# A memory phase written out turn by turn, and six first norms moved into the last MLP

## The chip, the cores and the metric

The kernel runs on one core of a Trainium2 chip. The metric is the device time of one execution in microseconds (us); three executions of the kernel before took 3708.88, 3715.40 and 3718.25 us, so the median is 3715.4 us. Five engines work side by side, each on its own list of instructions in a fixed order: TensorE (PE, with its weight loads as PEld), VectorE (DVE), ScalarE (ACT), GpSimd (POOL) and SyncE (SP, which here only starts transfers). They meet at semaphores: an instruction waits until a counter has reached a value, and counts another one up when it is done.

## What is computed

A small vision transformer over 64 images (197 tokens of width 128, four layers of attention and MLP) ends in a layer norm with weight and bias. Its tokens are joined with 32 text tokens to 229 per image, and pass a block with a fast-weight memory and one with 16 experts. What the change touches, cut from the reference:

```python
h = norm(h, norm_w, norm_b)                       # last line of the transformer: the "first norm"
h = concatenate([h, txt], axis=1)                 # 64 x 229 x 128
x = layernorm(h)                                  # the "second norm"
xc = causal_conv(x) + conv_b
q = xc @ q_w.T;  q = q / max(norm(q), 1e-12)      # Q of the memory
# eta, alpha: means of sigmoids over all images, one number per position
# scan over positions: o = q + gelu(q @ w1) @ w2;  w1, w2 <- w * alpha - 0.01 * eta
h = h + o
h = h + experts(layernorm(h))                     # router logits = layernorm(h) @ gate_w
```

Since every step of the scan multiplies both weights by one number and subtracts another from all their entries, the kernel keeps them as `decay * w - drift * ones`, and all positions can be done at once.

## The kernel before, in words

The tokens live in SBUF as `g.h`, in 32 pairs of images; a pair is four tiles of 99 rows by 128. The program is a list of phases, each closed by a barrier of all engines: `layers_phase` (patches, then four layers of attention and MLP), `fuse_phase` (first norm, joining, second norm, convolution, gates), `gate_phase` (decay and drift), `memory_phase`, and `tail_phase` (routing and experts). Within a phase each engine runs its own loop over turns `i`, and in turn `i` it does different steps for pairs `i`, `i+1`, `i+2` and so on, so that several pairs are under way. The order of the steps in a turn is written by hand, engine by engine.

In the last MLP (`mlp` in `layers_phase`, layer 3) a turn `k` of PE is the first product of pair `k+1` (L500), the second of pair `k` (L489) and a turning of pair `k+2` (L516). DVE does statistics of pair `k+4` (L842, L847), copies the turned tile `m_yT` (L853) and adds the residual, `m_h` (L859). ACT does the gelu (L618) and the scaling by the norm (L625); POOL adds the second bias (L705) and makes the norm's power of -1/2 (L711, L716).

In `fuse_phase` (turns from `-LAST` = -7) a pair goes through first statistics (`first_stats`, L1166, seven turns ahead), a power on POOL, `normalise` on ACT (L1040), `weight` on DVE (L1152), `bias` on POOL (L1099), second statistics (L1140), `scale` on DVE (L1132), turning on PE (L1000), a copy on ACT (L1051), and the convolution on PE (L991), which is four products with a diagonal of taps each. SP sends the finished pair to DRAM and fetches its text rows (L965); ahead of them in its queue stands one transfer of all the text, 1024 KB, from DRAM to DRAM (L958).

In `memory_phase` the steps of a pair are: copy of the convolved tile (`xc`, ACT L1402), product Q (PE L1342), squares (ACT L1386), power (POOL L1417, L1420), unit length (`qn`, DVE L1472), turning (PE L1335), times decay and drift (DVE L1451, twice), product U (PE L1365, L1366), gelu (ACT L1399), times decay (DVE L1478) and drift (POOL L1433), product O (PE L1350, L1352), residual (POOL L1414, DVE `h` L1456), statistics (DVE L1460, L1466), power (POOL L1424, L1428), the normalised tile `zn` (DVE L1485), its turning (PE L1359), two copies of it (ACT L1392, L1394) and the router's product (PE L1372). The helper `run_pairs` writes out the first and last turns and leaves the middle ones, two at a time, to a hardware loop on each engine. There is one bank for Q (`Qp`), and every ring of buffers has two.

## Time and profile before

| | |
|---|---|
| median of 3 runs | 3715.4 us |
| the profiled execution | 3721.96 us |
| its span in the profile | 3720.2 us |
| layers, up to the last `m_h` | 0 to 2600.7 us |
| fusion, first DVE work to last POOL work | 2602.0 to 2863.9 us |
| gates | 2864.8 to 2871.3 us |
| memory | 2872.2 to 3124.9 us |
| routing and experts | 3125.9 to 3720.2 us |

The stages were read off the timeline: each begins with the first instruction of its lines. The span is what the trace covers; the execution's own time is 1.8 us longer. An engine's busy share is an average over all stages, so the stages that the change touches are looked at one by one. "issue" is idle time for which the profile shows no cause.

### The profile page before, as it was taken

How to read it: one execution, taken by the hardware profiler on the slowest of the kernel's cores; microseconds unless marked ns; L12 is line 12 of the kernel's file. 1: busy time of each engine (PE TensorE's matmuls, PEld its weight loads, DVE VectorE, ACT ScalarE, POOL GpSimd, SP SyncE). 2: the span in 40 equal slices, each digit the busy share in tenths (PEclk: the TensorE clock that was granted, in tenths of full speed). 3: DMA queues.
4: the chain of work that ended last, by engine and by line, in shares of the span. 5: the costliest groups of instructions: out<-in, count | busy, mean ns of one | idle time of the engine just before them, and what ended most of it. 6: DMA issues, size and time to landing. Idle time of an engine off the chain costs nothing. (4 is left out here: it accounts for less than half of the span.)

```text
span 3720.2 us, 88953 instructions
## 1 busy us (share of the span) xinstructions
PE 3398.4 (91%) x29756; PEld 2586.1 (70%) x29756; DVE 2449.9 (66%) x6290; ACT 2003.7 (54%) x3884; POOL 2286.5 (61%) x2633
## 2 busy tenths in 40 slices
PE   7999999989999999999998999989798887999983
PEld 4577877767877777787776777777344766766762
DVE  2267777657777666777765777756896887975110
ACT  0156666646666665666664666666564443323331
POOL 0356664676666385666467666636896664377886
PEclk9999999999999999999999999999898998999997
DMA  6856665046666126666504667610110222133443
GB/s 221 263 113 121 130 128 97 8 92 131 128 130 129 38 47 115 124 129 129 96 8 94 127 126 131 128 35 3 48 34 22 58 63 57 34 96 82 68 62 32
DMA packets 456055, 342.03 MB, mean 92 GB/s; under 512 B 70660, under 2 KB 440172, under 8 KB 455596
## 3 DMA queue, kind: packets, MB, share of 16 engines
q1 hardware_dynamic: 404419, 275.69, 38.0%
q10 hardware_dynamic: 24224, 46.44, 3.9%
q0 software_dynamic: 27136, 16.42, 3.3%
q8 instruction: 150, 2.46, 0.3%
q14 instruction: 126, 1.02, 0.1%
HBM read 227.68 MB, written 109.29 MB: 91 GB/s over the span
## 5 line engine op out<-in xcount | busy, mean ns | idle before, releaser
L762 DVE TENSOR_REDUCE a_neg_max<-a_S 99x4 f32<-99x788 f32 x1024 | 1003.6, 980 | 490.1 <-PE a_S L337 486.1
L549 ACT ACTIVATE a_shared<-a_St 99x792 f32<-99x792 f32 (+1 forms) x1024 | 851.2, 831 | 640.8 <-PE a_St L354 629.5
L354 PE MATMUL a_St<-a_q_st,a_k_st 99*99 99x198 bf16 (+1 forms) x4096 | 528.6, 251 | 53.8 <-DMA a_q_st<-a_max_rows 37.5
L337 PE MATMUL a_S<-a_k_st,a_q_st 96*99 96x197 bf16 x4096 | 539.8, 254 | 39.4 <-DVE a_neg_max L762 39.4
L337 PEld LDWEIGHTS a_S<-a_k_st,a_q_st 96*99 96x99 bf16 x4096 | 390.9, 126 | 255.4 <-DVE a_neg_max L762 218.0
L373 PE MATMUL a_O<-a_shared,a_v_aug 99*32 99x198 f32 (+1 forms) x8192 | 463.8, 339 | 0.6
L354 PEld LDWEIGHTS a_St<-a_q_st,a_k_st 99*99 99x99 bf16 (+1 forms) x4096 | 390.3, 126 | 85.1 <-DMA a_q_st<-a_max_rows 38.3
L373 PEld LDWEIGHTS a_O<-a_shared,a_v_aug 99*32 99x32 f32 (+1 forms) x8192 | 246.7, 110 | 84.2 <-issue 1.5
L689 POOL CAST a_parts<-a_q_k 128x792 bf16<-128x792 f32 x128 | 108.0, 843 | 320.6 <-issue 278.4
L669 POOL CAST a_max_parts<-a_neg_max 99x32 bf16<-99x32 f32 x128 | 26.9, 210 | 413.7 <-DVE a_neg_max L762 413.7
L489 PEld LDWEIGHTS a_O<-a_w,a_shared 128*99 128x99 f32 x2048 | 242.6, 166 | 40.5 <-issue 22.8
L489 PE MATMUL a_O<-a_w,a_shared 128*99 128x128 f32 x2048 | 265.2, 273 | 0.9 <-DVE h L859 0.9
L1826 POOL DMA_INDIRECT out<-h,token x128 | 210.5, 1644 | 54.5 <-issue 36.1
L618 ACT ACTIVATE a_shared<-a_St,a_cols 128x396 f32<-128x396 f32 x256 | 150.2, 591 | 165.1 <-PE a_St L500 156.6
L691 POOL TENSOR_TENSOR a_q_k<-a_q_k,a_parts 128x792 f32<-128x792 f32 x128 | 216.1, 1689 | 10.3
L697 POOL TENSOR_TENSOR a_parts<-a_q_k,a_parts 128x792 bf16<-128x792 f32 x128 | 215.8, 1686 | 10.3
L500 PE MATMUL a_St<-a_shared,a_w 128*128 128x396 f32 x512 | 195.7, 505 | 0.0
L705 POOL TENSOR_TENSOR h<-h,a_rows 99x512 f32<-99x512 f32 x128 | 162.9, 1273 | 35.7 <-ACT a_shared L625 35.7
L1770 ACT ACTIVATE z_gel<-z_U,z_sb 128x458 f32<-128x458 f32 x128 | 81.9, 643 | 176.4 <-PE z_U L1648 167.8
L1770 ACT ACTIVATE z_gel<-z_U,z_eb 128x458 f32<-128x458 f32 x128 | 82.4, 644 | 164.7 <-PE z_U L1648 152.9
L1873 DVE TENSOR_TENSOR h<-z_O,xT 120x512 f32<-120x512 f32 x32 | 22.0, 689 | 225.0 <-DMA out<-h,token 176.1
L625 ACT ACTIVATE a_shared<-h,a_m_rstd 99x128 f32<-99x128 f32 x512 | 162.1, 390 | 3.2 <-POOL a_m_rstd L716 3.2
(262 smaller groups left out, 7367.1 us busy)
## 6 DMA issues: line engine op xcount, KB each, us to landing
a_shared<-in_x ACTq DMA_DIRECT2D x64, 594.0 KB, 5.0
spill_q<-a_parts SPq DMA_DIRECT2D x384, 99.0 KB
spill_k<-a_parts SPq DMA_DIRECT2D x384, 99.0 KB
a_k_st<-spill_k SPq DMA_DIRECT2D x128, 297.0 KB, 4.3
a_q_st<-spill_q SPq DMA_DIRECT2D x128, 297.0 KB, 6.5
a_k_st<-spill_k SPq DMA_DIRECT2D x128, 198.0 KB, 4.8
a_q_st<-spill_q SPq DMA_DIRECT2D x128, 198.0 KB, 6.8
a_k_st<-spill_k SPq DMA_DIRECT2D x128, 99.0 KB, 5.2
```

What stands on the lines that cost most here:

```text
L337: mm = nc.tensor.matmul(S[0:TC, j // 2, j % 2 * TB:j % 2 * TB + NTOK], q_st[p % 4][0:SPLIT, head, b * TB + c * TC:b * TB + (c + 1) * TC], ...
L354: mm = nc.tensor.matmul(St[0:keys, j // 2, j % 2 * TB:(j % 2 + 1) * TB], k_st[p][:, head, first:first + keys], q_st[p][:, head, b * TB:(b ...
L373: mm = nc.tensor.matmul(O[32 * j:32 * j + 32, half * TB:(half + 1) * TB], v_aug[p % 4][0:keys, 2 * b + c, half * 4 + j, :], probs[0:keys, ...
L489: mm = nc.tensor.matmul(O[0:TC, t * D:(t + 1) * D], gl[k % 2][:, h, t * TC:(t + 1) * TC], m.w2[:, h * D:(h + 1) * D], start=(h == 0), stop ...
L500: nc.tensor.matmul(St[:, h, 0:PW], m.w1[:, h * 128:(h + 1) * 128], m_yT[n % 2], start=True, stop=True).then_inc(s["m_fc1"], 1)
L549: nc.scalar.activation(probs[0:keys, u % 4, :].rearrange("p (x t) -> p x t", x=2), St[0:keys, :, 0:2 * TB], ACT.Exp).then_inc(s["probs"], 1)
L691: nc.gpsimd.tensor_tensor(q_k[:], q_k[:], parts[:, 0, :, :], ALU.subtract).then_inc(s["res"], 1)
L697: nc.gpsimd.tensor_tensor(parts[:, 2, :, :], q_k[:], parts[:, 1, :, :], ALU.subtract).then_inc(s["lo"], 1)
L705: nc.gpsimd.tensor_tensor(hp, hp, m.b2.unsqueeze(1).to_broadcast([TC, 4, D]), ALU.add).then_inc(s["m_bias"], 1)
L762: nc.vector.tensor_reduce(out.rearrange("p (x y) -> p x y", x=2), S[0:TC, :, 0:2 * TB].rearrange("p x (y t) -> p x y t", y=2)[:, :, :, 0:N ...
L1770: nc.scalar.activation(gel[n % 2][:, k, 0:WL], U[k][:, 0:WL], ACT.Gelu_apprx_tanh, bias=bias).then_inc(s["gelu"], 1)
L1826: nc.gpsimd.indirect_dma_start(out=out[:, :], out_offset=bass.IndirectOffsetOnAxis(g.token[0:n, e, k:k + 1].bitcast(U32), 0), in_=y[(2 * e ...
```

## The change

The first norm of pairs 0 to 5 is taken out of `fuse_phase` and done in place in `g.h` during the last MLP, in six parts per pair; part `k - NORM_AT[n]` of pair `n` stands behind `mlp(l, k)` in the program of DVE, ACT and POOL. In `fuse_phase` the six pairs are then read from `g.h`; `scale` of such a pair is two instructions. The norm's weight and bias are loaded in the first phase, and the zeroing of `gate_sum` goes from DVE to POOL.

`memory_phase` is written out for all turns. Q has two banks and is made four turns ahead of O (three before). Four instructions for `zn` go from DVE to ACT (with two small ones on DVE for variance and mean, and one on POOL for the shift). Both extra copies on ACT (`xc`, `zs`) go: PE reads `g.xT`. `hc`, `qn` and `zn` have four buffers, and the load of `hc` is issued a turn sooner. Decay is copied once to a PSUM bank, `Dp`.

```diff
+NORM_AT = (1, 6, 11, 16, 21, 26)
+NORMED = len(NORM_AT)
...
                                 maxed = i + 2 if k - at_turn >= MAXED_PART else i + 1
+                        else:
+                            for n in range(NORMED):
+                                norm(n, k - NORM_AT[n])
```

The parts of a norm on ACT:

```diff
+                def norm(n, part):
+                    if part in (3, 4):
+                        wait(act, s["e_shift"], n + 1)
+                        for t in range(2 * part - 6, 2 * part - 4):
+                            rows = g.h[0:TC, 4 * n + t, :]
+                            a = nc.scalar.activation(rows, rows, ACT.Identity, bias=e_shift[:, t, :], scale=e_rstd[:, t, :])
```

On POOL:

```diff
+                def norm(n, part):
+                    if part == 2:
+                        wait(pool, s["e_aggr"], n + 1)
+                        nc.gpsimd.tensor_tensor(e_ve[:, :, 0], e_mv[:, :, 1], g.eps[0:TC, 0:1].to_broadcast([TC, 4]),
+                                                ALU.add).then_inc(s["e_ve"], 1)
...
+                    if part == 5:
+                        wait(pool, s["e_xw"], n + 1)
+                        rows = g.h[0:TC, 4 * n:4 * n + 4, :]
+                        nc.gpsimd.tensor_tensor(rows, rows, g.norm[:, 1, :].unsqueeze(1).to_broadcast([TC, 4, D]),
+                                                ALU.add).then_inc(s["e_y"], 1)
```

On DVE:

```diff
+                def norm(n, part):
+                    if part in (0, 1):
+                        wait(dve, s["m_h"], at(DEPTH - 1, n + 1))
...
+                            op = nc.vector.bn_stats(e_stats[:, t, :], g.h[0:TC, 4 * n + t, :])
+                    if part == 2:
...
+                            op = nc.vector.bn_aggr(e_mv[:, t, :], e_stats[:, t, :])
+                    if part == 3:
...
+                        nc.vector.scalar_tensor_tensor(e_shift[:, :, 0], e_mv[:, :, 0], -1.0, e_rstd[:, :, 0],
+                                                       ALU.mult, ALU.mult).then_inc(s["e_shift"], 1)
+                    if part == 5:
+                        wait(dve, s["e_xn"], n + 1)
...
+                        nc.vector.tensor_tensor(rows, rows, g.norm[:, 0, :].unsqueeze(1).to_broadcast([TC, 4, D]),
+                                                ALU.mult).then_inc(s["e_xw"], 1)
```

In `fuse_phase`, on ACT, POOL and DVE:

```diff
-                    if live(i + 6):
+                    if NORMED <= i + 6 < PAIRS:
                         normalise(i + 6)
...
-                    if live(i + 5):
+                    if NORMED <= i + 5 < PAIRS:
                         bias(i + 5)
...
-                    if live(i + 7):
+                    if NORMED <= i + 7 < PAIRS:
                         first_stats(i + 7)
```

In `memory_phase`, PE's turn:

```diff
+                for i in range(-LAST, PAIRS + 3):
+                    if live(i + 2):
+                        q_turn(i + 2)
+                    if live(i + 4):
+                        q(i + 4)
+                    if live(i - 3):
+                        logit(i - 3)
+                    if live(i):
+                        down(i)
+                    if live(i + 2):
+                        up(i + 2)
+                    if live(i - 2):
+                        z_turn(i - 2)
```

POOL's turn there:

```diff
+                for i in range(-LAST, PAIRS + 2):
+                    if live(i - 1):
+                        deviation(i - 1)
+                    if live(i + 1):
+                        drifted(i + 1)
+                    if live(i + 4):
+                        inverse_norm(i + 4)
+                    if live(i + 1):
+                        residual(i + 1)
```

DVE's turn there:

```diff
+                for i in range(-LAST, PAIRS + 3):
+                    if live(i + 3):
+                        unit(i + 3)
+                    if live(i + 1):
+                        decayed(i + 1)
+                    if live(i + 2):
+                        both_q(i + 2)
+                    if live(i - 3):
+                        logits(i - 3)
+                    if live(i):
+                        residual(i)
```

Here `q`, `down`, `up`, `q_turn`, `z_turn` and `logit` are the products and turnings named above, `unit` is `qn`, `decayed` and `drifted` the gelu times decay and drift, `both_q` the turned Q times decay and drift, `deviation` the power and the shift, and `residual` on DVE the `h` add with the statistics behind it. `LAST` is 4 in `memory_phase`.

In the program of ACT, one turn in the middle of the memory phase stood like this before (`REGISTER_ALU` and `ISA` are the loop's bookkeeping; `y_zs` and `xT` are the two copies of the turned tile, `y_xc` the copy that Q is made from):

```order
L1386 ACTIVATE y_junk,y_ss<-y_Q 115x128 x4
L45 REGISTER_ALU x2
L1392 ACTIVATE y_zs<-y_ZT 128x458
L1394 ISA
L1394 ACTIVATE xT<-y_ZT 128x458
L45 ISA
L1399 ACTIVATE y_gel<-y_U 128x458
L1402 ISA
L1402 ACTIVATE y_xc<-xT 128x458
```

And in the same place of the changed kernel, on ACT, where `y_zn` is the normalised tile:

```order
L1472 ACTIVATE y_junk,y_ss<-y_Q 115x128 x4
L1464 ACTIVATE y_zn<-h,y_shift,y_rstd 115x128 x4
L1484 ACTIVATE y_gel<-y_U 128x458
L1478 ACTIVATE xT<-y_ZT 128x458
L1472 ACTIVATE y_junk,y_ss<-y_Q 115x128 x4
```

Two copies are gone, four instructions for `zn` stand between the squares and the gelu, and the copy of the turned tile stands last.

In the program of DVE, two turns of the last MLP before (`a_m_stats` and `a_m_mv` are the statistics of pair `k+4`, the COPY is `m_yT`, and the last row of a turn is `m_h`):

```order
L842 BN_STATS a_m_stats<-h 99x6 x4
L847 BN_AGGR a_m_mv<-a_m_stats 99x2 x4
L853 COPY a_shared<-a_M 128x396
L859 TENSOR_TENSOR h<-a_O,h 99x512
L842 BN_STATS a_m_stats<-h 99x6 x4
```

And with the change, on DVE, where the last part of one pair's first norm meets the first part of the next pair's (`a_e_stats` belongs to the norm that was moved in):

```order
L875 BN_STATS a_m_stats<-h 99x6 x4
L880 BN_AGGR a_m_mv<-a_m_stats 99x2 x4
L886 COPY a_shared<-a_M 128x396
L892 TENSOR_TENSOR h<-a_O,h 99x512
L928 TENSOR_TENSOR h<-h,norm 99x512
L911 BN_STATS a_e_stats<-h 99x6 x2
L875 BN_STATS a_m_stats<-h 99x6 x4
```

Three instructions stand between `m_h` and the next turn's statistics, since `NORM_AT` goes in steps of five and a norm has six parts.

At the head of `fuse_phase`, DVE's program before (`f_y` is the pair after the first norm, `f_z` after the second, `f_diag` the diagonals of taps):

```order
L1166 BN_STATS f_stats<-h 99x6 x4
L1173 BN_AGGR f_mv<-f_stats 99x2 x4
L1188 TENSOR_TENSOR f_centre<-ident,all_mean 128x128
L1191 TENSOR_SCALAR f_tap_diag<-ident,f_taps 128x128 x4
L1160 SCALAR_TENSOR_TENSOR f_shift<-f_mv,f_rstd 99x4
L1166 BN_STATS f_stats<-h 99x6 x4
L1152 TENSOR_TENSOR f_y<-f_y,f_norm 99x512
L1173 BN_AGGR f_mv<-f_stats 99x2 x4
L1197 COPY f_diag<-f_C 128x512
L1140 BN_STATS f_stats<-f_y 99x6 x5
```

And with the change, on DVE:

```order
L1210 BN_STATS f_stats<-h 99x6 x4
L1210 BN_STATS f_stats<-f_y 99x6
L1217 BN_AGGR f_mv<-f_stats 99x2 x5
L1257 TENSOR_TENSOR f_centre<-ident,all_mean 128x128
L1260 TENSOR_SCALAR f_tap_diag<-ident,f_taps 128x128 x4
L1197 TENSOR_TENSOR f_z<-h,f_rstd 99x512
L1199 TENSOR_TENSOR f_z<-f_y,f_rstd 99x128
```

The second statistics of pair 0 come first, the tap diagonals stand between them and its `f_z`, and no step of a first norm stands ahead of either.

## Rows read from the trace of the kernel before

**Rows 1.** The page, part 1: busy us (share of the span) xinstructions

```profile
PE 3398.4 (91%) x29756; PEld 2586.1 (70%) x29756; DVE 2449.9 (66%) x6290; ACT 2003.7 (54%) x3884; POOL 2286.5 (61%) x2633
```

**Rows 2.** Stages: busy us (xcount) of PE, PEld, DVE, ACT, POOL; PEclk, DMA share, GB/s

```profile
2390.00:2602.00 212.00, 198.13 (x1779) 159.49 (x1776) 132.18 (x411) 134.18 (x286) 104.90 (x136) 0.98 0.18 34
2600.00:2650.00 50.00, 23.26 (x63) 11.28 (x64) 38.53 (x170) 18.48 (x47) 32.43 (x37) 0.73 0.20 59
2650.00:2845.00 195.00, 192.83 (x569) 91.82 (x568) 182.03 (x573) 117.61 (x285) 174.27 (x178) 1.00 0.12 32
2910.00:3100.00 190.00, 163.00 (x1143) 132.51 (x1143) 167.62 (x470) 82.31 (x312) 126.36 (x156) 1.00 0.23 64
```

**Rows 3.** Groups by line, 2910 to 3100 us: names xcount | busy, mean ns | idle

```profile
L1485 DVE TENSOR_SCALAR y_zn<-h,y_mv,y_rstd 115x128 f32 (+1 forms) x105 | 57.2, 603 | 11.4 <-issue 6.8 <-POOL y_rstd L1428 4.6
```

**Rows 4.** Timeline of PE, memory phase: start us, us, engine, line, out<-in [idle before]

```profile
2997.39 1.03 PE L1365 MATMUL y_U<-y_q_decay,y_w 128*128 128x458 f32 x2 [0.60 <-DVE y_q_drift L1451]
2999.03 0.89 PE L1372 MATMUL y_L<-y_router,y_zs 128*115 128x16 f32 x8
3000.03 0.62 PE L1335 MATMUL y_QT<-ident,y_qn 115*128 115x115 f32 x4
3000.49 1.04 PE L1342 MATMUL y_Q<-y_w,y_xc 128*115 128x128 f32 x8
3001.99 0.47 PE L1350 MATMUL y_O<-y_w,y_g_decay 128*115 128x128 f32 x2 [0.46 <-POOL y_g_drift L1433]
3003.84 0.56 PE L1359 MATMUL y_ZT<-ident,y_zn 115*128 115x115 f32 x4
3004.24 0.94 PE L1365 MATMUL y_U<-y_q_decay,y_w 128*128 128x458 f32 x2
```

**Rows 5.** Timeline of DVE, memory phase: the first and the last of 32 `h` adds

```profile
2890.30 0.69 DVE L1456 TENSOR_TENSOR h<-y_O,y_hc 115x512 f32<-115x512 f32 x1 [1.33 <-PE y_O L1352]
3116.57 0.69 DVE L1456 TENSOR_TENSOR h<-y_O,y_hc 115x512 f32<-115x512 f32 x1 [1.41 <-POOL y_hc L1414]
```

**Rows 6.** Timelines of DVE, POOL, PE, ACT and SP at the head of fusion

```profile
2607.36 0.26 DVE L1188 TENSOR_TENSOR f_centre<-ident,all_mean 128x128 f32<-128x128 f32 x1
2611.92 1.06 DVE L1140 BATCH_NORM_STATS2 f_stats<-f_y 99x6 f32<-99x128 f32 x5 [0.51 <-POOL f_y L1099]
2616.37 1.88 DVE L1132 TENSOR_TENSOR f_z<-f_y,f_rstd 99x640 f32<-99x640 f32 x1 [1.04 <-POOL f_rstd L1093]
2616.31 1.26 POOL L1099 TENSOR_TENSOR f_y<-f_y,f_norm 99x512 f32<-99x512 f32 x1
2608.46 2.07 PE L1013 MATMUL f_C<-f_tap_diag,f_centre 128*128 128x512 f32 x2 [8.46 <-DVE f_tap_diag L1191]
2618.40 0.89 PE L1000 MATMUL f_T<-ident,f_z 99*128 99x99 f32 x4 [7.87 <-DVE f_z L1132]
2628.08 4.96 PE L991 MATMUL f_C<-f_zT,f_diag 128*128 128x458 f32 x8 [8.50 <-ACT f_zT L1053]
2625.89 1.65 ACT L1040 ACTIVATE f_y<-h,f_shift,f_rstd 99x128 f32<-99x128 f32 x4 [4.62 <-DVE f_shift L1160]
2627.45 0.48 ACT L1051 ACTIVATE f_zT<-f_T 128x394 f32<-128x394 f32 x1
2603.62 1.36 SPq L965 DMA_DIRECT2D f_y<-in_txt  x2
```

**Rows 7.** DMA issues from 2603.4 to 2605 us: KB each, median us to landing

```profile
f_y<-in_txt SPq DMA_DIRECT2D x2, 32.0 KB, 5.1
```

**Rows 8.** Timelines of the last MLP: PE, DVE, and DVE's last `h` add

```profile
2542.56 1.50 PE L500 MATMUL a_St<-a_shared,a_w 128*128 128x396 f32 x4
2545.98 1.50 PE L500 MATMUL a_St<-a_shared,a_w 128*128 128x396 f32 x4
2544.87 0.57 DVE L853 COPY a_shared<-a_M 128x396 f32<-128x396 f32 x1 [0.23 <-PE a_M L516]
2600.03 0.69 DVE L859 TENSOR_TENSOR h<-a_O,h 99x512 f32<-99x512 f32 x1 [2.14 <-PE a_O L489]
```

More of the change, by code:

```diff
@@ L303, in _ @@
                     sp.dma_start(dst, src).then_inc(s["p_const"], 16)
-                program(lambda k: None, prep, attn, lambda l, k, turned, maxed: None)(sp)
+                sp.dma_start(g.norm[:], A["norm"]).then_inc(s["e_norm"], 16)
+                program(lambda k: None, prep, attn, lambda l, k, turned, maxed: None, lambda n, part: None)(sp)
             @block.tensor
@@ L955, in _ @@
             def _(sp):
-                for dst, src, sem in ((norm, "norm", "f_norm"), (taps, "taps", "f_taps"), (gate_w, "gate_w", "f_gate_w")):
+                for dst, src, sem in ((taps, "taps", "f_taps"), (gate_w, "gate_w", "f_gate_w")):
                     sp.dma_start(dst[:], A[src]).then_inc(s[sem], 16)
@@ L1321, in _ @@
-                run_pairs(sp, body, 3)
-                for p in range(2):
-                    sp.wait_ge(sent[p], 32 * PAIRS)
+                sp.wait_ge(s["y_set"], SET)
+                for i in range(-LAST, PAIRS + 2):
+                    n = i + 3
+                    if live(n):
+                        wait(sp, s["y_h2"], n - 3)
+                        for t in range(4):
+                            row = n * WL + cols[t]
+                            sp.dma_start(hc[n % 4][0:rows[t], t, :], g.hcat[row:row + rows[t], :]).then_inc(hc_in[n % 4], 16)
+                    n = i - 1
+                    if live(n):
+                        wait(sp, s["y_zn"], n + 1)
+                        for t in range(4):
+                            row = n * WL + cols[t]
+                            sp.dma_start(g.table[row:row + rows[t], 0:D], zn[n % 4][0:rows[t], t, :]).then_inc(sent[n % 4], 16)
@@ L1375, in _, with q_turn, down @@
-                run_pairs(pe, body, 3)
+                def q_turn(n):
+                    wait(pe, s["y_qn"], n + 1)
+                    wait(pe, s["y_q2"], 2 * n)
+                    for t in range(4):
+                        mm = nc.tensor.transpose(QTp[:, cols[t]:cols[t] + rows[t]], qn[n % 4][0:rows[t], t, :],
+                                                 g.ident[0:rows[t], 0:rows[t]])
+                    mm.then_inc(s["y_qT"], 1)
+                def down(n):
+                    wait(pe, s["y_decayed"], n + 1)
+                    wait(pe, s["y_drifted"], n + 1)
+                    wait(pe, s["y_h2"], n)
+                    for t in range(4):
+                        nc.tensor.matmul(Op[0:TL, t * D:(t + 1) * D], g_decay[n % 2][:, cols[t]:cols[t] + TL],
+                                         w[:, 2, :], start=True, stop=False)
+                        mm = nc.tensor.matmul(Op[0:TL, t * D:(t + 1) * D], g_drift[n % 2][:, cols[t]:cols[t] + TL],
+                                              g.minus[:], start=False, stop=True)
+                    mm.then_inc(s["y_down"], 1)
@@ new lines, in q, with z_turn @@
+                def q(n):
+                    wait(pe, s["y_qn"], n - 1)
+                    wait(pe, s["y_sq"], n - 1)
+                    for t in range(4):
+                        mm = nc.tensor.matmul(Qp[n % 2][0:TL, t * D:(t + 1) * D], xT(n, t, TL), w[:, 0, :], start=True, stop=True)
+                    mm.then_inc(s["y_q"], 1)
+                def z_turn(n):
+                    wait(pe, s["y_zn"], n + 1)
+                    wait(pe, s["y_zT"], n)
+                    for t in range(4):
+                        mm = nc.tensor.transpose(ZTp[:, cols[t]:cols[t] + rows[t]], zn[n % 4][0:rows[t], t, :],
+                                                 g.ident[0:rows[t], 0:rows[t]])
+                    mm.then_inc(s["y_turned"], 1)
@@ new lines, in up, with logit @@
+                def up(n):
+                    wait(pe, s["y_q2"], 2 * (n + 1))
+                    wait(pe, s["y_gelu"], n)
+                    nc.tensor.matmul(Up[:, 0:WL], w[:, 1, :], q_decay[:], start=True, stop=False)
+                    nc.tensor.matmul(Up[:, 0:WL], g.minus[:], q_drift[:], start=False, stop=True).then_inc(s["y_up"], 1)
+                def logit(n):
+                    wait(pe, s["y_zT"], n + 1)
+                    wait(pe, s["y_lg"], n)
+                    for t in range(4):
+                        mm = nc.tensor.matmul(Lp[0:TL, t * 16:(t + 1) * 16], xT(n, t, TL), router[:], start=True, stop=True)
+                    mm.then_inc(s["y_logit"], 1)
@@ L1404, in _, with normalise @@
-                run_pairs(act, body, 4)
+                def normalise(n):
+                    wait(act, s["y_shift"], n + 1)
+                    wait(act, s["y_turned"], n - 3)
+                    wait(act, sent[n % 4], 64 * (n // 4))
+                    for t in range(4):
+                        a = nc.scalar.activation(zn[n % 4][:, t, :], g.h[0:TL, 4 * n + t, :], ACT.Identity,
+                                                 bias=shift[n % 2][:, t, :], scale=rstd[n % 2][:, t, :])
+                    a.then_inc(s["y_zn"], 1)
@@ new lines, in squares, with turned_out @@
+                def squares(n):
+                    wait(act, s["y_q"], n + 1)
+                    wait(act, s["y_max"], n)
+                    for t in range(4):
+                        a = nc.scalar.activation(junk[:, t, :], Qp[n % 2][0:TL, t * D:(t + 1) * D], ACT.Square,
+                                                 accum_out=ss[:, t:t + 1])
+                    a.then_inc(s["y_sq"], 1)
+                def turned_out(n):
+                    wait(act, s["y_turned"], n + 1)
+                    nc.scalar.activation(g.xT[:, n * WL:(n + 1) * WL], ZTp[:, 0:WL], ACT.Copy).then_inc(s["y_zT"], 1)
@@ new lines, in gelu @@
+                def gelu(n):
+                    wait(act, s["y_up"], n + 1)
+                    wait(act, s["y_decayed"], n - 1)
+                    wait(act, s["y_drifted"], n - 1)
+                    nc.scalar.activation(gel[n % 2][:], Up[:, 0:WL], ACT.Gelu).then_inc(s["y_gelu"], 1)
+                for i in range(-LAST, PAIRS + 2):
+                    if live(i + 4):
+                        squares(i + 4)
+                    if live(i - 1):
+                        normalise(i - 1)
+                    if live(i + 2):
+                        gelu(i + 2)
+                    if live(i - 2):
+                        turned_out(i - 2)
```

369 lines of the change are left out of this document (160 added, 209 removed).

## The prediction

> **What bounds the kernel now.** I read the page first: PE is busy 91% of the span [rows 1], so a change pays only where PE idles. Then the stages. In the last MLP PE is busy 198 of 212 us, in full fusion 193 of 195, but in the first 50 us of fusion only 23 of 50, and in the steady memory phase 163 of 190 [rows 2]. Those two are the places where time can come from; the MLP is one where it can be lost. The granted clock is 1.00 in the steady stages and 0.73 in the head of fusion, where PE mostly waits.
>
> In the memory phase the first and last of 32 `h` adds begin at 2890.30 and 3116.57 [rows 5]: 226.3 us over 31 turns, 7.30 each. In 190 us that is 26 turns, so a turn costs, from [rows 2], DVE 167.6 / 26 = 6.45, ACT 82.3 / 26 = 3.17, POOL 126.4 / 26 = 4.86. DVE comes nearest to the turn, and with its waits it is what closes it: the four `zn` instructions are 57.2 / 26 = 2.20 of it [rows 3], and O waits for POOL's product, which stands behind what DVE finished late [rows 4].
>
> PE's own need is read from starts [rows 4]: turning to Q 0.46, Q 1.04, O to its successor 1.85, turning of `zn` 0.40, U 1.64, router 0.89: 6.28. The tails of Q and of the router product lie under what follows (a turning lasts 0.62 but is followed after 0.46), so some 0.15 each goes off: 6.0.
>
> **The memory phase.** PE's products are the same ones. DVE loses 2.20 and gains two instructions on four columns per row: 0 to 0.3, I take 0.3; 4.55 remains. ACT gains four instructions like the ones that took 1.65 in fusion [rows 6] and loses two copies; without counting those it has 4.82. POOL swaps one tiny instruction for another: 4.86. So the longest is PE, at 6.0, if no ring through the engines is longer. The tightest ring: O of pair i, then on DVE the `h` add, statistics, `unit`, `decayed` and both products, then U of the next turn, which on PE comes one turn (6.0) after O's end. DVE's whole turn is 4.55, and two hand-overs of about 0.5 (the idle time of a released engine is 0.46 and 0.51 in [rows 4, 6]) make 5.5. POOL's list, 4.86 with two such, is 5.9: just under. Squares, `zn` and gelu on ACT come from products of the same turn and have at least 1.0 to spare. The load of `hc` is a turn earlier with four buffers, so its landing has over a turn's room. I take 6.0: 31 x (7.30 - 6.0) = 40.3 saved. Were the Q and router tails not hidden it would be 6.28, and 31.6.
>
> The ends: before the first O there now stand a U, a turning and a Q more, 1.64 + 0.46 + 1.04 = 3.1 [rows 4], and `decayed` of pair 0 stands behind one more `unit`: +3.4. In the last four turns Q, and in the last two also U, are missing, until DVE's 4.55 plus hand-overs bounds: about 0.75 each, -3. Behind the last `h`, four ACT instructions (1.65) replace DVE's and one hand-over comes in: +1. The new zeroing and the copy of decay lie under the load of the weights. Sum: -40.3 + 3.4 - 3 + 1 = **-39**.
>
> **The head of fusion.** The first convolution starts at 2628.08; PE waits 8.50 for the copy of the turned pair, and ACT does that copy at 2627.45 because it stands behind `normalise` of a later pair, begun at 2625.89 [rows 6]. Without six first norms nothing stands there. What is late next is pair 0's text: issued at 2603.62 and landed 5.1 later [rows 6, 7], behind the 1024 KB of text in the same queue, so at 2608.7; one load fewer ahead of it gives 2608.5. From there: statistics of five tiles 1.06 [rows 6] and their aggregation, about 0.35 (estimate from the five statistics: a third), 2609.9; then, as before, from the centring matrix at 2607.36 to the end of the product at 2608.46 + 2.07 = 2610.53, 3.2: 2613.1. Pair 0's `f_z` is done under it. Turning 0.89, the two parts of the copy 0.7 (the larger is 0.48), and the convolution starts at 2614.9: 13.2 sooner. From the first convolution on the turns stay what they were, since pairs from 6 on still have their first norm in the same turns. Zeroing `gate_sum` on POOL lies under the text's transfer. If the text landed 3 us later, that much less; if DVE's lighter first turns let PE run ahead, some 3 more.
>
> **The last MLP.** A turn is 2545.98 - 2542.56 = 3.42, and DVE's copy `m_yT` ends at 2545.44, 0.54 before PE's next product needs it; DVE waits 0.23 before that copy [rows 8]. So DVE may be 0.77 late per turn. Two statistics (0.42) or an aggregation fit. In the five turns where `weight` of one pair and two statistics of the next meet (third pair of order lists above), 0.68 + 0.42 = 1.1 to 1.2 is added: 0.4 of stall each, **+2** in all. ACT's two parts (0.8) and POOL's power and add lie in waits of theirs that PE's product does not touch for more than a turn. The last pair's `weight` and `bias` come behind the last `m_h` (2600.03): 0.68 + 1.26 and a hand-over, +2.1 before fusion can start. So fusion's net is -13.2 + 2.1 = **-11**.
>
> Sum: -39 - 11 + 2 = -48 on the profiled 3721.96 (span 3720.2 and 1.8 around it): 3674. That execution is 6.6 above the median of the runs, so the forecast for the median is 3715.4 - 48 = **3667**.
>
> **A rule that speaks against the change.** POOL's add began at 2616.31 and took 1.26; DVE's `f_z`, both inputs in SBUF, began 0.06 later and took 1.88, that is, until POOL was done and then its own 0.68 [rows 6]. The moved `weight` on DVE is such an instruction, and POOL's add of the second MLP bias runs at about the time when it is due. If it comes behind that add, it is up to 1.26 longer, and DVE 1.26 + 0.4 = 1.7 late, five times: 8 instead of 2. It comes first if POOL's add is itself late, for which it waits on ACT, which in these turns has a part of the norm ahead of it. The Trainium skill, SBUF — State Buffer, section "Who interferes with whom", states this as an exclusive lock that whoever issues first holds for the whole instruction, with DVE instructions of two SBUF inputs among those concerned; the `f_z` row agrees. The new memory order would by the same rule gain from `Dp`, since no large DVE instruction there has two SBUF inputs any more; the rule gives 3667 or 3673 according to who is first in the MLP.
>
> **Rivals.** (a) *DVE behind POOL in the MLP*, as worked out: -42, 3673. For it: the row; against it: POOL's own lateness. (b) *POOL becomes the bound of the memory turn.* Its five steps wait on DVE, ACT and each other; with four hand-overs of 0.5 exposed the turn is 4.86 + 2.0 = 6.86, and the phase gains 31 x 0.44 = 13.6 less 3.4 + 1 at the ends, 9: total -9 - 11 + 2 = -18, 3697. For it: POOL has the longest list after PE. Against it: its waits fall on things done up to a turn earlier. (c) *PE's clock stays low in the memory phase.* In the head of fusion PE was busy less than half of the time and the granted clock fell to 0.73, and four turnings of 99 columns took 0.89 where four of 115 take 0.62 at a clock of 1.00 [rows 2, 4, 6]. The deeper start of the memory phase is such a stretch; were the clock to stay at the lower of its two levels (1.2 instead of 2.4 GHz), a turn's 6.0 of products would be up to 12. Each such turn costs 6, so from nine such turns (48 / 6 = 8) the kernel is slower than before; at twelve it is 3667 + 72 = 3739. Against it: with PE busy 163 of 190 the clock was 1.00, and it would be busier. (d) *The written-out turns change nothing*, because the ring through DVE, POOL and PE is what takes 7.30 and not DVE's work: only fusion pays, the deeper ends cost 4, so -11 + 2 + 4 = -5, 3710.
>
> **How the numbers follow.** Forecast 0.70, own range 3655 to 3683 (turn 5.9 to 6.3, fusion 8 to 14, MLP 0 to 5); (a) 0.10; (b) 0.12; (c) 0.05; (d) 0.03. A measurement of this kernel tells 0.3%, 11 us, from no change. Faster: 0.70 + 0.10 + 0.12 = 0.92; same: (d), 0.03; slower: (c), 0.05. The range takes in (a) and most of the way to (b): 3652 to 3693.
>
> **What would show it.** Right: `h` adds 6.0 apart with PE without waits of weight between; the first convolution 28 - 11 = 17 us after the last `m_h` rather than 28; `m_yT` late in five turns of the last MLP. Wrong: a releaser other than PE's own order ahead of O or U in most memory turns; text landing late; turns of 12; or the last MLP longer by more than 10.

## The result, and the profile after

Over eight executions the changed kernel took 3660.89 us in the median (3651.33 to 3671.03); the kernel before, on the same chip, 3719.6. The ratio is 0.984, with a 95% interval of 0.9819 to 0.9861: some 59 us faster, or 52 to 67 by the interval. The forecast was 3667. The execution that was profiled took 3659.18 us with a span of 3657.4, that is 62.8 under the profiled one of before.

The page's busy times, and the four stages that answer to [rows 2] (columns as there):

```profile
PE 3380.8 (92%) x29756; PEld 2581.3 (71%) x29756; DVE 2384.2 (65%) x6229; ACT 2018.6 (55%) x3948; POOL 2279.2 (62%) x2634
```

```profile
2390.00:2602.00 212.00, 197.29 (x1790) 157.91 (x1782) 142.69 (x478) 142.06 (x312) 120.28 (x157) 1.00 0.18 34
2598.00:2650.00 52.00, 36.99 (x103) 18.37 (x104) 36.03 (x165) 18.39 (x45) 28.86 (x34) 0.84 0.23 66
2650.00:2845.00 195.00, 193.28 (x570) 93.01 (x569) 171.59 (x530) 116.81 (x281) 167.95 (x172) 1.00 0.11 29
2890.00:3050.00 160.00, 158.76 (x1206) 135.37 (x1204) 124.34 (x442) 99.42 (x368) 132.03 (x164) 1.00 0.30 81
```

In the head of fusion PE is now busy 37 of 52 us, and in the memory phase 158.8 of 160. At 27.7 turns in those 160 us DVE has 4.49 us of a turn, ACT 3.59, POOL 4.77.

The first and the last of the 32 `h` adds, which answer to [rows 5]:

```profile
2879.04 0.69 DVE L1559 TENSOR_TENSOR h<-y_O,y_hc 115x512 f32<-115x512 f32 x1 [0.72 <-PE y_O L1409]
...
3053.53 0.69 DVE L1559 TENSOR_TENSOR h<-y_O,y_hc 115x512 f32<-115x512 f32 x1 [1.44 <-PE y_O L1409]
```

174.5 us rather than 226.3. The turns between these adds are 4.57, 5.00, 6.21, then 24 of 5.77, then 5.43, 5.43, 5.44 and 3.85.

One turn of PE in the memory phase, the first row of each step, and the next turn's first; this answers to [rows 4]:

```profile
2971.61 0.56 PE L1398 MATMUL y_QT<-ident,y_qn 115*128 115x115 f32 x4
2972.01 1.04 PE L1417 MATMUL y_Q<-y_w,xT 128*115 128x128 f32 x8
2972.89 0.89 PE L1438 MATMUL y_L<-y_router,xT 128*115 128x16 f32 x8
2973.62 0.46 PE L1407 MATMUL y_O<-y_w,y_g_decay 128*115 128x128 f32 x2
...
2975.44 0.93 PE L1431 MATMUL y_U<-y_q_decay,y_w 128*128 128x458 f32 x2
...
2976.98 0.57 PE L1424 MATMUL y_ZT<-ident,y_zn 115*128 115x115 f32 x4
2977.39 0.56 PE L1398 MATMUL y_QT<-ident,y_qn 115*128 115x115 f32 x4
```

No row carries a wait, nor do those left out. The steps are 0.40, 0.88, 0.73, 1.82, 1.54 and 0.41: 5.78. The largest waits of the same stretch, 2890 to 3050 us, by who waited, for whom, the total, how often and the longest, are those of other engines; PE itself waits 1.2 us in all, three times, for ACT's `xT`:

```profile
ACT y_gel L1484 <- PE y_U L1432: 40.0, 28, 1.6
DVE h L1559 <- PE y_O L1409: 32.0, 28, 1.6
POOL y_rstd L1520 <- DVE y_nm L1574: 23.7, 28, 1.8
```

The head of fusion, from the last early norm's bias to the first convolution, timelines of all engines; it answers to [rows 6]:

```profile
2598.76 1.26 POOL L750 TENSOR_TENSOR h<-h,norm 99x512 f32<-99x512 f32 x1 [7.12 <-DVE h L928]
...
2602.56 1.23 SPq L1027 DMA_DIRECT2D f_y<-in_txt  x2
...
2607.70 0.87 DVE L1210 BATCH_NORM_STATS2 f_stats<-h 99x6 f32<-99x128 f32 x4 [5.90 <-DMA f_y<-in_txt]
...
2610.26 2.07 PE L1077 MATMUL f_C<-f_tap_diag,f_centre 128*128 128x512 f32 x2 [12.91 <-DVE f_tap_diag L1260]
...
2612.12 0.88 PE L1064 MATMUL f_T<-ident,f_z 99*128 99x99 f32 x4
...
2613.43 0.50 ACT L1114 ACTIVATE f_zT<-f_T 128x394 f32<-128x394 f32 x1 [18.56 <-PE f_T L1066]
...
2614.18 2.63 PE L1055 MATMUL f_C<-f_zT,f_diag 128*128 128x458 f32 x3 [0.88 <-ACT f_zT L1116]
```

The text is what the first statistics wait for, 5.90 us, and the convolution follows 6.5 us behind them, at 2614.18, 16.8 us after the last `m_h` of the MLP (2597.39) where before it was 28.1.

In the last MLP, DVE's `m_h` and `weight` and PE's first product around the first `weight`, which answer to [rows 8]:

```profile
2511.23 1.50 PE L509 MATMUL a_St<-a_shared,a_w 128*128 128x396 f32 x4
2512.03 0.68 DVE L928 TENSOR_TENSOR h<-h,norm 99x512 f32<-99x512 f32 x1
2512.63 0.48 DVE L911 BATCH_NORM_STATS2 a_e_stats<-h 99x6 f32<-99x128 f32 x2
2512.80 1.27 POOL L750 TENSOR_TENSOR h<-h,norm 99x512 f32<-99x512 f32 x1 [1.53 <-DVE h L928]
...
2514.22 0.53 DVE L886 COPY a_shared<-a_M 128x396 f32<-128x396 f32 x1
...
2514.81 1.60 PE L509 MATMUL a_St<-a_shared,a_w 128*128 128x396 f32 x4
...
2518.34 1.50 PE L509 MATMUL a_St<-a_shared,a_w 128*128 128x396 f32 x4
```

PE's product comes 3.58 and 3.53 after the one before it, where a turn was 3.42: 0.27 lost at a `weight` that meets two statistics. Five of them make the 1.3 us by which this MLP is longer.

### The profile page after: what moved, and what is told of

Its sections match the earlier page's. It is cut to its first block and busy times, and to the rows that moved or that the text cites. A ratio compares the mean times of both kernels' runs of the same rounds, so it can differ in the third digit from the quotient of the medians.

```text
span 3657.4 us, 87958 instructions
## 1 busy us (share of the span) xinstructions
PE 3380.8 (92%) x29756; PEld 2581.3 (71%) x29756; DVE 2384.2 (65%) x6229; ACT 2018.6 (55%) x3948; POOL 2279.2 (62%) x2634
## 3 DMA queue, kind: packets, MB, share of 16 engines
q14 instruction: 135, 1.11, 0.1%
## 5 line engine op out<-in xcount | busy, mean ns | idle before, releaser
L1981 DVE TENSOR_TENSOR h<-z_O,xT 120x512 f32<-120x512 f32 x32 | 22.0, 689 | 223.7 <-DMA out<-h,token 175.0
```

## The experiments

Each profiled execution is cut at the same six points, since the 2,480 us before the last MLP, whose code is the same in all of them but for one small load of the norm's weights, took 2472.5 to 2498.2 us, a spread of 26, which hides small effects in a whole time. The stretches, worked out from the first and last starts of `m_h`, convolution and `h` add, in us:

| kernel | last MLP | its end to first convolution | convolutions | to first `h` add | 31 turns of memory |
|---|---|---|---|---|---|
| before | 105.2 | 28.1 | 224.3 | 37.9 | 226.3 |
| after | 106.5 | 16.8 | 223.3 | 41.5 | 174.5 |
| new memory phase alone | 105.2 | 28.0 | 224.4 | 42.3 | 175.0 |
| early norms alone | 106.5 | 19.2 | 223.4 | 38.0 | 228.2 |
| before, loops written out | 105.2 | 28.0 | 224.3 | 38.2 | 224.6 |
| after, `zn` on DVE | 106.5 | 19.4 | 223.4 | 41.2 | 179.0 |
| after, `zn` on DVE at once | 106.5 | 16.6 | 223.4 | 42.3 | 242.9 |
| after, Q a turn later | 106.5 | 16.8 | 223.5 | 42.7 | 210.4 |
| after, decay from SBUF | 106.5 | 19.1 | 223.5 | 42.1 | 174.5 |
| after, no drift in O | 106.5 | 19.2 | 223.5 | 41.7 | 156.7 |
| after, subtraction on DVE | 106.5 | 19.3 | 223.3 | 42.2 | 212.8 |
| after, text later | 106.5 | 13.6 | 223.3 | 42.3 | 174.5 |
| after, five norms | 105.2 | 17.5 | 226.3 | 42.3 | 174.5 |
| the last three together | 105.2 | 11.7 | 225.6 | 40.7 | 209.9 |

### The two parts by themselves

The memory phase as a whole, taken over into the kernel before:

```diff
-    xT = nc.sbuf_tensor("xT", [D, T], F32)
+    xT = nc.sbuf_tensor("xT", [D, T + 1], F32)
-def memory_phase(nc, g, A):   # before
+def memory_phase(nc, g, A):   # after
```

> The kernel before with the new memory phase alone; the last MLP and the fusion stage as before. If the parts add up as the two profiles put them: from the first to the last residual addition 226.3 -> 174.5 us, 3.6 more ahead of the first and 2.5 behind the last, so about 46 us less than before (ratio 0.988), the convolution's start 28 us behind the last m_h as before. Rival, that the six early norms help the memory phase too (less left over in the queues): a gain clearly under 40 us here.

Measured: ratio 0.988 (0.9849 to 0.9911), 3666.25 us against 3708.45; the adds over 175.0 us, as in the new kernel, so the early norms do not shorten the memory phase. The other part, the old memory phase in the new kernel:

```diff
-def memory_phase(nc, g, A):   # after
+def memory_phase(nc, g, A):   # before
```

> The new kernel with the old memory phase put back; six pairs' first norm inside the last MLP stays. If the parts add up: +1.3 in the last MLP, 11.3 less from its last m_h to the first convolution, 1 less over the convolutions, so about 11 us less than before (ratio 0.997). Rival, that the convolutions after the head wait for the text or for the pairs behind the sixth: under 5 us.

Measured: ratio 0.9985 (0.9969 to 1.0001), 3704.43 us against 3708.45: 5.6 less by the ratio, with an interval of about 0 to 11.5, which leaves the rival's 5 open. The stretches say +1.3, -8.9 and -0.9, so 8.5 less up to the end of the convolutions; the old memory phase took 1.9 more in this execution than in the one of before. The head is 2.4 longer here than in the profiled execution of the new kernel, and one row tells why, the first statistics on DVE:

```profile
2604.01 0.87 DVE L1210 BATCH_NORM_STATS2 f_stats<-h 99x6 f32<-99x128 f32 x4 [8.29 <-DMA f_y<-in_txt]
```

The wait for the text is 8.29 rather than 5.90. In the profiles of the eight kernels that share this head and its early norms, it comes out at 16.6 to 16.8 three times, with waits of 5.73 to 5.90 for the text, and at 19.1 to 19.4 five times, with waits of 8.15 to 8.56. Why the text lands at two times is not shown. The parts add up within the intervals, the memory phase has about four fifths of the gain by the stretches, and the early norms give 8 to 11 according to how the text lands.

### Is it the loop?

```diff
-    loops = (PAIRS - depth) // 2
-    for i in range(-depth, 2):
-        step(i)
-    with eng.Fori(1, loops) as j:
-        for p in range(2):
-            body(j * 2 + p, p, lambda k: True)
-    for i in range(2 * loops, PAIRS):
+    for i in range(-depth, PAIRS):
         step(i)
```

> The kernel before with its loops over pairs written out as straight code (memory, second MLP, wherever the helper is used), no order and no bank changed. My theory: a memory turn is closed by VectorE's z_n and by waits among the engines, not by the loop's own instructions; turn stays at 7.2 to 7.3 us, the kernel within 5 us of before. Rival: the loop's branches and register arithmetic are the cost; then the turn falls toward 6 us and the kernel by up to 40 us.

Measured: ratio 1.0004 (0.9986 to 1.0021); the adds over 224.6 us, 7.25 a turn. Writing out the turns, by itself, gives 1.7 us in the memory phase in these two profiles. The rival, 40 us, falls.

### Is it `zn` on another engine?

```diff
 # DVE, in a turn
+                    if live(i - 1):
+                        normalise(i - 1)      # four tensor_scalar, rstd and shift
                     if live(i):
                         residual(i)
```

> The new kernel with z_n computed on VectorE again (four instructions, multiply and add), in front of the residual addition; all else new. My theory: VectorE's 4.49 us of a turn plus 4 x 0.28 to 0.71 us (alone, or beside GpSimd) is 5.6 to 7.3, which no longer fits under TensorE's 5.77; turn 6.3 to 7.2, and the kernel 15 to 45 us slower than the new one. Rival, that Q's earlier place and its second bank make the gain: turn stays at 5.8, the kernel as the new one.

Measured: ratio 0.9839 (0.9809 to 0.987), the same as the new kernel; the adds over 179.0 us, 4.5 more, of which 4.1 are in the last four turns; in the middle the turn is 5.77 as in the new kernel. My theory fell and the rival's turn of 5.8 held. The stage from 2900 to 3050 us, and the group of `zn` there (count, then busy us and mean ns):

```profile
2900.00:3050.00 150.00, 149.44 (x1133) 127.31 (x1131) 144.84 (x517) 53.58 (x245) 123.64 (x153) 1.00 0.30 82
```

```profile
L1579 DVE TENSOR_SCALAR y_zn<-h,y_rstd,y_shift 115x128 f32<-115x128 f32 x103 | 30.9, 360 | 0.0
```

DVE is busy 144.84 of 150, 5.57 of a turn, and PE 149.44: PE is still the bound, with DVE just under it. A `zn` instruction takes 360 ns in the mean where before it took 603 [rows 3]. In the kernel before, four of them began at 2964.29, 0.22 behind POOL's product, and took 1.79. At the new place they begin when that product has 0.24 left to run, and small instructions of POOL follow:

```profile
2955.32 1.11 DVE L1579 TENSOR_SCALAR y_zn<-h,y_rstd,y_shift 115x128 f32<-115x128 f32 x4
```

The Trainium skill, SBUF — State Buffer, section "Who interferes with whom", names tensor_scalar among the DVE instructions that can take the ports shared with GpSimd, where whoever issues first blocks the other. The 1.79 beside that product and the 1.11 mostly without it agree with this.

If not the engine, then the time at which `zn` comes:

```diff
-                    if live(i - 1):
-                        normalise(i - 1)
                     if live(i):
                         residual(i)
+                    if live(i):
+                        normalise(i)
```

> As the run with z_n on VectorE, but z_n of pair i right behind the residual addition of pair i, as before the change, not a turn later. Theory: VectorE's 5.57 us of a turn (144.84 in 150 us, 26 turns) plus the time that it must now wait for GpSimd's power and product (1.5 to 2): a turn of 7.0 to 7.5, the additions over 217 to 232 us. So it is the turn's delay, not the other engine, that pays. Rival, that GpSimd is early enough: 179 us as in that run.

Measured, in one execution: 3722.19 us; the adds over 242.9 us, 7.83 a turn in the mean and 7.89 in the middle, more than predicted and more than before. Timeline of one turn on DVE and POOL:

```profile
2953.96 0.16 DVE L1572 TENSOR_SCALAR y_nm<-y_mv 115x4 f32<-115x4 f32 x1
2954.20 1.02 POOL L1518 TENSOR_TENSOR y_rstd<-y_ve,neg_half 115x4 f32<-115x4 f32 x1 [1.60 <-DVE y_nm L1572]
2955.30 0.20 POOL L1521 TENSOR_TENSOR y_shift<-y_nm,y_rstd 115x4 f32<-115x4 f32 x1
2955.46 1.16 POOL L1499 TENSOR_TENSOR y_g_drift<-y_gel,drift 128x458 f32<-128x458 f32 x1
2955.54 1.92 DVE L1579 TENSOR_SCALAR y_zn<-h,y_rstd,y_shift 115x128 f32<-115x128 f32 x4 [1.42 <-POOL y_shift L1521]
```

DVE waits 1.42 for POOL, and then the four `zn` take 1.92, since POOL's product started just ahead of them; in the run with `zn` a turn later the four took 1.11. From 2900 to 3030 us, 16.5 such turns, DVE is busy 105.39, which is 6.4 of a turn, and waits 24.1 for POOL ahead of `zn`, which is 1.5: together the whole turn of 7.89. So in the new order the same four instructions on the same engine cost nothing in the middle turn, or 2.1 us, according to when they come. In the kernel before `zn` also stood in the turn of the statistics, and DVE idled 11.4 us ahead of it in 26 turns [rows 3], 0.44 each. That its place made that turn long too is likely, but no run moved `zn` in the kernel before.

### Is it Q a turn sooner?

```diff
 # PE, ACT, POOL
-                    if live(i + 4):
-                        q(i + 4)              # and squares, inverse_norm
+                    if live(i + 3):
+                        q(i + 3)
 # DVE: unit(i + 3) from the start of the turn to its end
```

> The new kernel with Q, its squares and its inverse norm put back by one turn (Q of pair i + 3 in turn i), so that VectorE's `unit` of that pair stands at the end of VectorE's turn as before. Theory: the chain turning, Q, four squares on ScalarE, two instructions on GpSimd, `unit` must then run inside one turn, in front of the next turn's turning; the 32 residual additions stretch from 174.5 to between 195 and 225 us (a turn of 6.3 to 7.2). Rival, that the order of VectorE and GpSimd and z_n a turn later are the whole gain: 174 to 180 us.

Measured, in one execution: 3688.7 us; the adds over 210.4 us, 6.79 a turn in the mean and 7.02 in the middle, as the theory had it. PE's wait in 2900 to 3030 us, and one row of it:

```profile
PE y_QT L1398 <- DVE y_qn L1580: 19.6, 19, 1.0
```

```profile
2952.01 0.62 PE L1398 MATMUL y_QT<-ident,y_qn 115*128 115x115 f32 x4 [1.03 <-DVE y_qn L1580]
```

PE waits 1.03 for `qn` at the head of each turn, the end of the chain Q, squares, power, `qn`. So, taken from the new kernel, Q's earlier turn is worth 36 us (210.4 - 174.5), and `zn` a turn later 64 (242.9 - 179.0). These are not shares of the 52 us gained: each was taken from the new kernel, and their sum is 100. A kernel without both was not run.

One more part of the change has no run of its own, the load of `hc` a turn sooner into four buffers. In the kernel before POOL waited for it, as its waits from 2910 to 3100 us show, and in the new one no such wait is left:

```profile
POOL y_hc L1414 <- DMA y_hc<-hcat: 16.9, 22, 1.3
```

What that load is worth, or the two copies that ACT no longer makes, is not shown.

### Is PE the bound now?

```diff
-                        nc.tensor.matmul(Op[...], g_decay[...], w[:, 2, :], start=True, stop=False)
-                        mm = nc.tensor.matmul(Op[...], g_drift[...], g.minus[:], start=False, stop=True)
+                        mm = nc.tensor.matmul(Op[...], g_decay[...], w[:, 2, :], start=True, stop=True)
```

> The new kernel with the drift product of O left out (four matrix products less in a turn, about 0.9 us of TensorE; the output then lacks the drift part of o). Theory, that TensorE's own products are the turn: 5.77 falls by 0.6 to 0.9, to no less than GpSimd's 4.77 and its waits: the additions over 148 to 160 us. Rival, that a ring through VectorE and GpSimd is what takes 5.77: 172 to 175 us.

Measured, in one execution: 3628.2 us; the adds over 156.7 us. PE's O products of two turns:

```profile
2949.76 1.11 PE L1407 MATMUL y_O<-y_w,y_g_decay 128*115 128x128 f32 x8
...
2954.90 1.11 PE L1407 MATMUL y_O<-y_w,y_g_decay 128*115 128x128 f32 x8
```

5.14 between them, where it was 5.77: 0.63 less, for 0.74 of products left out (from O to U 1.08 rather than 1.82). So PE's products are what takes 5.77. DVE comes next, busy 97.94 of 100 us from 2900 on in this run. Where PE waits for another engine from 2900 to 3000 us, it is for a short time, as in this line of its weight loads' waits:

```profile
PEld y_U L1429 <- DVE y_q_drift L1547: 3.5, 19, 0.2
```

### Does the copy of decay in PSUM matter?

```diff
-                    nc.vector.tensor_tensor(g_decay[n % 2][:, 0:WL], Dp[:, 0:WL], gel[n % 2][:],
+                    nc.vector.tensor_tensor(g_decay[n % 2][:, 0:WL], decay, gel[n % 2][:],
```

> The new kernel with the product of gelu and decay reading decay from SBUF, as before the change, rather than its copy in PSUM. Theory: VectorE's instruction then gets in GpSimd's way (or the other way round) for up to 1.3 us a turn, which VectorE's 4.49 in 5.77 hides: the additions over 174 to 178 us. Rival, that the copy in PSUM is what keeps O's inputs early: 185 us and more.

Measured, in one execution: 3652.12 us; the adds over 174.5 us, to a tenth those of the new kernel. The row of that product in this kernel from 2900 to 3050 us, and in the new one:

```profile
L1542 DVE TENSOR_TENSOR y_g_decay<-decay,y_gel 128x458 f32<-128x458 f32 x25 | 15.7, 626 | 0.0
```

```profile
L1542 DVE TENSOR_TENSOR y_g_decay<-y_D,y_gel 128x458 f32<-128x458 f32 x26 | 16.2, 625 | 0.0
```

The same duration, and the theory held at its lower end. In the timeline it begins at 2951.11, beside POOL's power on 115x4 (2950.68, 1.02 us), and has ended before POOL's product on 128x458 begins at 2951.94: with this order the two large ones do not meet.

### Three attempts at a faster kernel

TensorE being the bound, U's second product can go to DVE, which has 1.3 us of a turn to spare:

```diff
-                    nc.tensor.matmul(Up[:, 0:WL], g.minus[:], q_drift[:], start=False, stop=True)
+                def subtract(n):                # DVE, at the end of turn n - 2
+                    nc.vector.tensor_tensor(less[:], Up[:, 0:WL], q_drift[:], ALU.subtract)
-                    nc.scalar.activation(gel[n % 2][:], Up[:, 0:WL], ACT.Gelu)
+                    nc.scalar.activation(gel[n % 2][:], less[:], ACT.Gelu)
```

> The new kernel with U's second product (minus the drift part, one of two passes of 458 columns, 0.77 us of TensorE a turn) taken over by VectorE: one subtraction of 0.6 us from U's bank behind the statistics, and gelu reads its result. Theory, TensorE is the turn and VectorE has room: TensorE 5.0, VectorE 5.1, so a turn of 5.2 to 5.6, the additions over 161 to 174 us, 0 to 13 us less than the new kernel. Rival, that the hand-over U, VectorE, ScalarE, then decayed and drifted is now too long for the turn: the additions over 176 to 190 us, the kernel slower than the new one.

Measured: ratio 0.9939 (0.992 to 0.9958), slower than the new kernel; the adds over 212.8 us, 6.86 a turn in the mean and 6.78 in the middle. Both ranges missed: slower, as the rival said, but by more than its 176 to 190, and by another wait than it named. Timeline of DVE, ACT and PE:

```profile
2953.73 0.69 DVE L1564 TENSOR_TENSOR h<-y_O,y_hc 115x512 f32<-115x512 f32 x1 [1.46 <-PE y_O L1410]
...
2955.93 0.63 DVE L1554 TENSOR_TENSOR y_less<-y_U,y_q_drift 128x458 f32<-128x458 f32 x1
...
2956.59 0.58 ACT L1484 ACTIVATE y_gel<-y_less 128x458 f32<-128x458 f32 x1 [3.21 <-DVE y_less L1554]
2957.08 0.54 ACT L1478 ACTIVATE xT<-y_ZT 128x458 f32<-128x458 f32 x1
...
2957.67 0.98 PE L1438 MATMUL y_L<-y_router,xT 128*115 128x16 f32 x8 [1.52 <-ACT xT L1478]
2958.49 0.45 PE L1408 MATMUL y_O<-y_w,y_g_decay 128*115 128x128 f32 x2
```

The gelu waits 3.21 for DVE, and behind it in ACT's list stands the copy `xT`, for which PE's router product waits 1.52, with O behind that. O, add, statistics, subtraction, gelu, copy, router, O: read off these rows, a ring of 6.8. Whether it would fit with the copy ahead of the gelu was not tried.

The other two touch the head of fusion and the MLP:

```diff
-                sp.dma_start(g.hcat[0:T, :]..., A["txt"]...).then_inc(s["f_txt"], 16)
                 for i in range(-LAST, PAIRS):
+                    if i == 4 - LAST:
+                        sp.dma_start(g.hcat[0:T, :]..., A["txt"]...).then_inc(s["f_txt"], 16)
```

> The new kernel with the 1024 KB text copy issued behind the first six text loads of the fusion stage rather than ahead of them. Theory, the first convolution waits for pair 0's text, and that for the copy ahead of it in the queue: VectorE's wait of 5.9 us for the text falls to 2 to 4, and the first convolution comes 13 to 15 us behind the last addition of the MLP, not 16.7 to 19.4. Rival, that the text takes its 5 us whatever is ahead of it: 16.7 to 19.4 as before.

Measured, in one execution: 3663.79 us. The first statistics on DVE:

```profile
2611.81 0.87 DVE L1211 BATCH_NORM_STATS2 f_stats<-h 99x6 f32<-99x128 f32 x4 [2.72 <-DMA f_y<-in_txt]
```

The wait for the text is 2.72 rather than 5.7 to 8.6, and the convolution comes 13.6 us behind the MLP: 3.0 to 5.8 sooner, with the convolutions as long as before. The theory held; the whole time cannot show it, as this execution had the slowest front part of all (2498.2).

```diff
-NORM_AT = (1, 6, 11, 16, 21, 26)
+NORM_AT = (1, 7, 13, 19, 25)
```

> The new kernel with five early first norms in place of six (pairs 0 to 4, one every six turns, the last ended a turn before the MLP's end). Theory: no turn has `weight` and two statistics together, so the last MLP falls back from 106.5 to 105.2 to 105.6 us from first to last addition; pair 5's first norm in the fusion stage costs 0 to 1 there. Rival, that the `weight` alone costs the turn (it stands between two copies that TensorE waits for): 106.3 and more.

Measured, in one execution: 3661.74 us. The MLP falls back to 105.2 as the theory said, but the convolutions take 226.3 rather than 223.3. The first two convolutions in this kernel:

```profile
2613.39 5.87 PE L1055 MATMUL f_C<-f_zT,f_diag 128*128 128x458 f32 x8 [0.88 <-ACT f_zT L1116]
2623.40 6.00 PE L1055 MATMUL f_C<-f_zT,f_diag 128*128 128x458 f32 x8 [3.59 <-ACT f_zT L1116]
```

The second waits 3.59 and starts 10.0 after the first (7.1 in the new kernel): the first norm of pair 5 on ACT stands in front of a copy again. The cost in fusion was put at 0 to 1 and is 3, so nothing is gained: from the MLP to the last convolution 349.0, against 346.6 in the new kernel, and 349.1 in the early norms alone, where the text was waited for about as long as here (8.29, here 8.59).

> The text copy behind the first loads, five early norms and U's subtraction on VectorE, all at once. If each does what its theory says: 3 + 1 + 0 to 13 us, so 4 to 17 us below the new kernel (ratio to before 0.979 to 0.983). If all three rivals hold, the same as the new kernel or slower (0.984 to 0.988).

Measured: ratio 0.9923 (0.9906 to 0.9941), slower than either expectation. The subtraction decides; the stretches from the MLP to the last convolution, 105.2 + 11.7 + 225.6 = 342.5, are 4.1 less than the new kernel's 346.6. With the text moved alone they are 343.4, so 3.2 of the 4.1 are the text's part; the 0.9 left for five norms is too little for one profile each to show. No version that was timed beats the new kernel. The one that the stretches point to is the new kernel with the text later, at 3 to 6 us less, less than a whole time of this kernel can tell.

## Why the prediction was right, and where it was off

- **Two places, and where they end.** The gain came from the memory phase (-51.8 between the adds, +3.6 ahead of the first, +2.5 behind the last) and from the head of fusion (-11.3, then -1.0 over the convolutions), and the MLP lost 1.3. That makes -56.7 where -48 was forecast; the other 6 between the two profiled executions lie in stretches whose code is the same. Since 48 lies under the 52 to 67 of the interval, the gain was forecast too small. That 3667 still came within 6 us of 3660.89 is partly luck: it started from 3715.4, the median of three runs, where eight gave 3719.6.
- **The memory turn: the mis-sized step.** PE was named as the bound at 6.0, in a range of 5.9 to 6.3; it is the bound, at 5.77, below that range. The term that failed is the sum over [rows 4]. Q at 1.04 and the router at 0.89, each less 0.15, were right (0.88 and 0.73), and so was the turning of `zn` at 0.40 (0.41). Too long were U at 1.64 (1.54), the turning to Q at 0.46 (0.40) and O at 1.85 (1.82): all three were read right behind idle time of PE, 0.60, 0.11 and 0.46 us. Where PE had not waited, the same trace has 1.54 for U already, from 2967.60 to the router's product at 2969.14. This is 31 x 0.23 = 7.1 of the 8.5 missed between the first and the last add. The other 1.5 is in the first three turns (15.8 instead of 17.3), where PE does not yet have the turning of `zn` and the router's product in every turn. The last four turns were put at 3 less in all, and are.
- **The lists of the others.** DVE 4.55, POOL 4.86 and ACT under 4.82 were predicted; 4.49, 4.77 and 3.59 are read.
- **Another engine for `zn` was not needed.** The prediction took away `zn`'s 2.20 from DVE because DVE, with its waits, "closes" the turn. That DVE can close it is borne out by the run with `zn` at once, where its work and its wait fill 7.89. But with `zn` on DVE a turn later the time stayed (0.9839), with 4.5 us lost: there it waits for nothing, costs 1.1 to 1.4, and fits under PE. What pays is the time of two steps, Q and `zn`, as the runs at 210.4 and 242.9 show: each puts POOL's power and its hand-overs back inside a turn. The prediction had no term for what either of them saves.
- **The ends.** +3.4 ahead of the first add, measured 3.6, and 4.3 to 4.4 in three other profiles with this memory phase. The sum used steps at a clock of 1.00, but the granted clock was 0.51 from 2866 to 2872 us, and the first two products of U took 1.89 and 1.73, where in the middle they take 0.93. That 3.4 came out close is therefore partly luck. Behind the last +1, measured 2.5.
- **The head.** -11 predicted, -11.3 measured in the profiled execution; but with the text landing later, as in five other profiles, it is -9. The condition ("if the text landed 3 us later, that much less") was the right one to name, and the run with the text copy moved shows the wait behind it. The terms as written add up to 2614.7 rather than 2614.9 for the first convolution, and the convolutions, put at no change, gave 1.0.
- **The MLP.** +2 predicted as 5 x 0.4; 5 x 0.27 = 1.3 measured.
- **Rivals.** (a) did not occur: all six `weight` instructions took 0.68, and POOL's second bias came after the first norm's bias, which itself waits for `weight`. (b) was not the case: POOL's list and its waits fit even into 5.14, in the run without the drift product. (c) came true for the start only: the clock was 0.50 to 0.51 from 2860 to 2872, before the first O, and 1.00 from there to 3050, so no full turn ran at the lower level. (d) fell with the turn of 5.77.
- **`Dp`.** The rule was said to give the new order a gain from `Dp`; with decay read from SBUF the adds took the same 174.5.

## What to carry to other kernels

When a turn is longer than any engine's list, look for a chain of steps that has to run inside one turn, and give each of its slow hand-overs a turn of its own; which engine does the work matters less, as long as its list still fits. What a step needs on the bound engine is read from starts in a stretch where that engine does not wait. A subtraction that takes load off the bound engine can lose more than it saves, through what stands behind the waiting instruction in another engine's list.

## What was not expected of the hardware

- Four `zn` instructions of DVE took 1.11 us where mostly small instructions of POOL ran beside them, and 1.92 when POOL's product on 128x458 started 0.08 ahead of them. In the kernel before the mean was 603 ns each, in the one with `zn` a turn later 360.
- A hardware loop over two turns on each of five engines cost nothing that could be measured (ratio 1.0004, 0.9986 to 1.0021).
- A 32 KB text load behind the 1024 KB copy in the same queue kept DVE waiting 5.7 to 8.6 us, and 2.72 with the copy issued behind the first loads.
- In the kernel with `zn` at once, with PE busy 107.58 of 130 us, the granted clock was 0.93; with Q a turn later, busy 110.42 of 130, it was 1.00:

```profile
2900.00:3030.00 130.00, 107.58 (x730) 87.98 (x728) 105.39 (x327) 35.93 (x168) 79.54 (x100) 0.93 0.21 60
```

```profile
2900.00:3030.00 130.00, 110.42 (x807) 90.68 (x806) 88.33 (x302) 66.93 (x255) 89.61 (x112) 1.00 0.25 68
```

PE waited up to 1.9 us at a time in the first and 1.03 in the second. The lower clock is no part of the first one's turn as far as the rows show, since DVE's list and its wait account for the 7.89 of a middle turn.
